# A fused RWKV layer and mixture of experts on one core: store before prefetch, zeros on two queues, and the first three steps in another order

## The chip, the cores and the metric

The kernel runs on one core of a Trainium2 chip. The metric is the device time of one execution in microseconds. The engines are TensorE (PE, with its weight loads PEld), VectorE (DVE), ScalarE (ACT), GpSimd (POOL) and SyncE (SP); each runs its own instruction stream in order and waits on semaphores. DMAs are issued by SP, ACT and POOL.

## What is computed

The input is x of 1 x 4096 x 256 (f32), the output the same shape. Cut to what matters:

```
x = x + layernorm(rwkv_layer(layernorm(x)))          # time mix, then channel mix
x = x + layernorm(moe(layernorm(x)))

rwkv_layer: k, v, r = W(mix of each row with the row before it)
            a, b = running sums over the 4096 rows, with a decay
            x += Wo (sigmoid(r) * (e1*a + e2*v) / (e1*b + e2))
            x += sigmoid(Wr mix) * Wv(relu(Wk mix)^2)
moe:        shared = geglu(x, w1s, w2s, w3s)
            idx    = argmax(x @ Wg)                  # 8 experts, each row goes to one
            out    = shared + geglu(x, W1[idx], W2[idx], W3[idx])
```

## The kernel before

Weights and activations are split into two f16 halves, "hi" (a rounded copy) and "lo" (the rest), and a product is three matmuls: hi hi, hi lo, lo hi. These are lines 365 to 367.

**Chunks.** The 4096 rows are cut into 16 chunks of 256. A software pipeline runs steps i = -1 to 17. In step i, chunk c0 = i goes through the time mix, c1 = i-1 through the channel mix, c2 = i-2 through shared experts and routing, and c3 = i-3 has its results stored. Steps -1 to 5 and 16, 17 are written out; those between are a hardware loop. Each engine has a function `step` with the order of its work written by hand, and it is this order that the change edits. A call does nothing when its chunk does not exist. `at_step(i, n)` holds only in the written-out step n.

**The head.** The kernel's own weights are nine pieces: 0 to 2 (k, v, r), 3 (fr), 4 (the gate), 5 (fk), 6 to 8 (w1s, w2s, w3s). SP loads a piece into a raw buffer (`load_own`, L273), ACT writes its hi half (`own_hi`, L672), DVE its lo half (`own_lo`, L998). The tables `OWN_HI`, `OWN_LO` and `OWN_LOADS` say in which step, and at which place `own(part)` of the step, each is done. Buffers are shared: piece 7 can be loaded only when the lo half of piece 5 is done. PE waits for six pieces before the channel mix of step 1 and for eight before the shared experts of step 2.

In a step DVE does in turn: the running maximum `tops`, `distances`, `own(3)`, the halo of the channel mix, the moments of the next chunk, `mix2` (L1043), `xf_lo` (L1235), `mix2_lo` (L1049), `kept` (L1072), two scans, `shared(0)` and `shared(1)` (L1228), den_old, num_old and den_now, `own(0)`, `gate`, the halo of the time mix (L1023), den_r, `num` (L1115), `mix0` for three matrices of the next chunk (L1033, two instructions each), where `divide` (a reciprocal, L1105) stands behind the second and `rw` (L1120) behind that, then the third, then `x3`, `own(1)`, and `x2` (L1127), which waits for PE's `output()` (L587).

ACT does in turn `own(0)`, the norm `xn2T`, `value`, `xf` (the normalized routed input), `above(0)` (L746), `xf_hi` (L767), `above(1)`, the copies `mix2_hi` (L774), `exps(0)`, `receptance`, `exps(1)` (L753), `own(1)`, `gelu(0)`, `gelu(1)` (L802), the norm of the next chunk (`ln0`, L700), the ReLUs and squares with `xnT` (L694) between them, `mix_hi`, `sh_hi`, `own(2)`, `gelu(2)`, `gelu(3)` and `ln2`. POOL does the differences, inverse standard deviations (`inverse0` to `inverse3`), the lo halves `mix_lo` and `sh_lo` (L1573), and the scatter of finished rows.

**The passage.** Finished rows of a chunk (normalized input, residual and shared output) are scattered by POOL with indirect DMAs (L1612) to `routed_rows` in DRAM, 128 rows of 3120 bytes each time, into the region of the row's expert. There are two buffers of rows; `x1_sum` (L1157) of chunk 15 writes the buffer from which chunk 13 is stored, so it waits for semaphore `scattered1`. In step 17 DVE ranks the last chunk's rows and writes `end_at`, the first free row of each expert. SP then runs three functions: `likely_slots` loads expert 0's split weights into both halves of `arena` (five DMAs of 1 MB, L315, L317, L321), `zeros_at_ends` writes a block of 128 zero rows behind each expert's region (eight DMAs, L300 and L301, each with a register load), and `first_slots` waits for all of these and loads the rows of slots 0 and 1 (L332, L333). After this 39 slots of 128 rows run, each through the weights of one expert, and the outputs are scattered to `out`.

Of the kernel before, what the change touches and what calls it, by code (L numbers as in the profile page):

```python
# [19 lines left out]
E = 8  # L20
# [25 lines left out]
def build(nc, a):  # L46
    ctx = ExitStack()
    with ctx:
# [147 lines left out]
        OWN_HI = {(-2, 0): (0, 3), (-1, 2): (3, 4), (0, 0): (4, 6), (0, 2): (6, 7), (1, 1): (7, 9)}  # L196
        OWN_LO = {(-2, 0): (0, 3), (-1, 1): (3, 4), (0, 1): (4, 6), (1, 3): (6, 7), (2, 3): (7, 8), (2, 0): (8, 9)}
# [69 lines left out]
        def _(sp):  # L267
# [27 lines left out]
            def zeros_at_ends():  # L295

                sp.wait_ge(S("end_at"), 1)
                sp.wait_ge(S("zero_row"), 1)
                for e in range(E):
                    at = sp.value_load(end_at[0:1, e:e + 1], min_val=0, max_val=E * REGION - P)  # L300
                    sp.dma_start(routed_rows[bass.ds(at, P)], zero_row).then_inc(S("zeroed"), 16)  # L301
# [7 lines left out]
            def likely_slots():  # L309

                for m in range(3):
                    sp.wait_ge(S(f"expert_lo{m}"), E)
                    sp.wait_ge(S(f"expert_out{m}"), 16 * (E - 1))
# [350 lines left out]
        def _(act):  # L664
# [57 lines left out]
            def step(i, p, h):  # L722
# [109 lines left out]

                def late_hi():
                    for e, m in late_piece(i, p, h):
                        expert_hi(e, m)
# [17 lines left out]
                own(0)  # L853
                xn2T_norm()
                value()
                if not at_step(i, NC + 1):
                    xf(c2, p)
                above(0)
                if not at_step(i, NC + 1):
                    xf_hi(c2)  # L860
                above(1)
                mix2_hi(1)
                mix2_hi(0)
                exps(0)
# [4 lines left out]
                if at_step(i, NC):  # L869
                    late_hi()  # L870
                gelu(1)
# [17 lines left out]
                sh_hi(0)  # L889
                if at_step(i, NC + 1):  # L890
                    gelu(2)
                mix_hi(1)
                sh_hi(1)
                if not at_step(i, NC):
                    late_hi()
                    early_hi()
# [6 lines left out]
                gelu(3)  # L903
# [77 lines left out]
        def _(dve):  # L981
# [239 lines left out]
            def step(i, p, h):  # L1221
# [47 lines left out]
                if on(i + 1) and not at_step(i, -1):  # L1269
                    ln0_moments(i + 1)  # L1270
                if on(c1):
                    mix2(c1, 1 - p)
                xf_lo()
# [14 lines left out]
                if on(c1):  # L1288
                    mix2_lo(c1, 1)
                    mix2_lo(c1, 0)  # L1290
                if on(c0):
# [19 lines left out]
                if on(i + 1):  # L1311
# [7 lines left out]
                if on(c0):  # L1319
                    rw(c0)  # L1320
                if on(i + 1):
# [391 lines left out]
```

## Time and profile before

| | |
|---|---|
| median of 3 runs | 1005.57 us (1005.17 to 1005.67) |
| profiled execution | 1008.09 us |
| its span, first to last instruction | 1006.1 us |
| mean granted TensorE clock | 0.972 of full speed |
| PE busy / DVE / ACT / POOL | 930.5 / 721.6 / 585.8 / 588.9 us |

The rows further down come from this one profiled execution; their times count from the start of its span. A timeline row gives start, length, engine, line, operation, out<-in with shapes, how many instructions were merged, and in brackets the idle time of the engine before it with what ended it.

### The profile page before, as it was taken

How to read it: one execution, taken by the hardware profiler on the slowest of the kernel's cores; microseconds unless marked ns; L12 is line 12 of the kernel's file. 1: busy time of each engine (PE TensorE's matmuls, PEld its weight loads, DVE VectorE, ACT ScalarE, POOL GpSimd, SP SyncE). 2: the span in 40 equal slices, each digit the busy share in tenths (PEclk: the TensorE clock that was granted, in tenths of full speed). 3: DMA queues.
4: the chain of work that ended last, by engine and by line, in shares of the span. 5: the costliest groups of instructions: out<-in, count | busy, mean ns of one | idle time of the engine just before them, and what ended most of it. 6: DMA issues, size and time to landing. Idle time of an engine off the chain costs nothing.

```text
span 1006.1 us, 27987 instructions
## 1 busy us (share of the span) xinstructions
PE 930.5 (92%) x9734; PEld 840.3 (84%) x9734; DVE 721.6 (72%) x1651; ACT 585.8 (58%) x1014; POOL 588.9 (59%) x800
## 2 busy tenths in 40 slices
PE   2377999999999999999999999779999999999994
PEld 2266888888888888888888878679999999999994
DVE  6888999999999999999999985524444444444442
ACT  4486777878878868868868755223333333333330
POOL 5446667767867866866866542434454555555553
PEclk9697999999999999999999999889999999999998
DMA  7112252351352252153162253935787778576510
GB/s 239 64 54 75 84 178 66 115 198 48 115 211 66 80 209 82 64 209 104 43 224 81 86 209 121 322 139 171 246 273 232 236 264 272 159 260 209 164 56 21
DMA packets 82089, 152.09 MB, mean 151 GB/s; under 512 B 5421, under 2 KB 62894, under 8 KB 76912
## 3 DMA queue, kind: packets, MB, share of 16 engines
q1 hardware_dynamic: 35104, 73.99, 21.5%
q10 hardware_dynamic: 42368, 60.38, 18.7%
q0 software_dynamic: 4560, 16.98, 4.4%
q8 instruction: 33, 0.54, 0.2%
q14 instruction: 24, 0.20, 0.1%
HBM read 183.59 MB, written 46.25 MB: 228 GB/s over the span
## 4 chain that ended last, share of the span: by engine, by line
PE 70%; DVE 8%; POOL 7%; issue 6%; ACT 3%; DMA 2%; ACTq 1%; SPq 1%; POOLq 0%; DVEq 0%
PE up L365 14%; PE up L367 14%; PE up L366 14%; PE yp L365 6%; PE yp L367 6%; PE yp L366 6%; PE yp L571 2%; PE yp L574 2%; PE yp L587 2%; PE tp L374 2%; DVE arena L1004 1%; POOL mix_s L1579 1%; DVE er L1105 1%; POOL routed_rows L1612 1%; POOL sh_s L1573 1%
## 5 line engine op out<-in xcount | busy, mean ns | idle before, releaser
L365 PE MATMUL up<-mix_s,arena 128*128 128x128 f16 x1248 | 213.4, 220 | 0.0
L366 PE MATMUL up<-mix_s,arena 128*128 128x128 f16 x1248 | 213.3, 220 | 0.0
L367 PE MATMUL up<-mix_s,arena 128*128 128x128 f16 x1248 | 213.3, 220 | 0.0
L365 PE MATMUL up<-xf_s,arena 128*128 128x256 f16 x512 | 140.6, 275 | 1.9 <-issue 1.9
L1678 POOL TENSOR_TENSOR kf_s<-ex,kf_s 128x512 f16<-128x512 f32 x78 | 90.1, 1156 | 87.9 <-ACT kf_s L964 87.8
L367 PE MATMUL up<-xf_s,arena 128*128 128x256 f16 x512 | 140.7, 275 | 0.0
L366 PE MATMUL up<-xf_s,arena 128*128 128x256 f16 x512 | 140.7, 275 | 0.0
L1445 DVE SCALAR_TENSOR_TENSOR ex<-up,ex 128x512 f32<-128x512 f32 x78 | 54.0, 692 | 105.8 <-ACT ex L958 105.6
L365 PEld LDWEIGHTS up<-mix_s,arena 128*128 128x128 f16 x1248 | 123.0, 99 | 1.0 <-DVE ex L1445 0.8
L366 PEld LDWEIGHTS up<-mix_s,arena 128*128 128x128 f16 x1248 | 123.0, 99 | 0.4
L367 PEld LDWEIGHTS up<-mix_s,arena 128*128 128x128 f16 x1248 | 123.0, 99 | 0.0
L958 ACT ACTIVATE ex<-up 128x512 f32<-128x512 f32 x78 | 46.0, 589 | 109.3 <-PE up L367 71.8
L1573 POOL TENSOR_TENSOR sh_s<-gu,sh_s 128x512 f16<-128x512 f32 x64 | 76.1, 1191 | 37.2 <-ACT sh_s L809 36.9
L964 ACT ACTIVATE kf_s<-ex 128x512 f16<-128x512 f32 x78 | 49.2, 630 | 77.9 <-DVE ex L1445 67.1
L365 PE MATMUL yp<-arena,kf_s 128*128 128x256 f16 x312 | 85.0, 273 | 1.0 <-issue 0.7
L367 PE MATMUL yp<-arena,kf_s 128*128 128x256 f16 x312 | 85.0, 273 | 0.0
L366 PE MATMUL yp<-arena,kf_s 128*128 128x256 f16 x312 | 85.0, 273 | 0.0
L1579 POOL TENSOR_TENSOR mix_s<-mixed,mix_s 128x512 f16<-128x512 f32 x48 | 57.9, 1220 | 41.6 <-ACT mix_s L816 41.6
L365 PE MATMUL yp<-arena,sh_s 128*128 128x256 f16 x256 | 70.8, 277 | 9.3 <-POOL sh_s L1573 9.3
L1526 POOL TENSOR_TENSOR delta<-xnT 128x512 f32<-128x512 f32 x16 | 24.0, 1498 | 80.8 <-DVE xnT L1023 80.8
L367 PE MATMUL yp<-arena,sh_s 128*128 128x256 f16 x256 | 70.8, 277 | 0.0
L366 PE MATMUL yp<-arena,sh_s 128*128 128x256 f16 x256 | 70.8, 277 | 0.0
(226 smaller groups left out, 2910.0 us busy)
## 6 DMA issues: line engine op xcount, KB each, us to landing
arena<-w_split ACTq DMA_DIRECT2D x113, 1024.0 KB
arena<-in_W SPq DMA_DIRECT2D x24, 1024.0 KB, 6.9
w_split<-arena SPq DMA_DIRECT2D x24, 1024.0 KB, 9.5
rows<-routed_rows ACTq DMA_DIRECT2D x39, 261.0 KB, 2.9
arena<-w_split SPq DMA_DIRECT2D x9, 1024.0 KB
normed<-routed_rows ACTq DMA_DIRECT2D x37, 128.0 KB, 2.5
x_in<-in_x SPq DMA_DIRECT2D x16, 256.0 KB, 2.8
x_res<-in_x SPq DMA_DIRECT2D x16, 256.0 KB, 2.8
```

Source lines behind the costliest of these rows:

```text
L365: pe.matmul(out, stat(0), mov(0), start=first, stop=False)
L366: pe.matmul(out, stat(0), mov(1), start=False, stop=False)
L367: return pe.matmul(out, stat(1), mov(0), start=False, stop=last)
L374: m = pe.transpose(bank[:, k, t * P:(t + 1) * P], src[:, t, k * P:(k + 1) * P], ident[:])
L571: pe.matmul(yp[1][:, 0, :], kf[:, f, 0:P], w_fv[:, f, :], start=(f == 0), stop=(f == FT - 1))
L958: act.activation(slot_g[q], up[2 * q][:].rearrange("p k n -> p (k n)"), ACT.Gelu, scale=1 / WS).then_inc(S("slot_gelu"), 1)
L964: act.activation(slot_h[b][:, 0, q * FT // 2:(q + 1) * FT // 2, :], slot_g[q].rearrange("p (f n) -> p f n", n=P), ACT.Copy).then_inc(S("sl ...
L1445: dve.scalar_tensor_tensor(out=slot_g[q], in0=up[2 * q + 1][:].rearrange("p k n -> p (k n)"), scalar=HS / WS, in1=slot_g[q], op0=ALU.mult, ...
L1526: pool.tensor_tensor(out[:], x[:, :, 1:CH + 1], x[:, :, 0:CH], ALU.subtract).then_inc(S(done), 1)
L1573: pool.tensor_tensor(sh_s[:, 1, 2 * g:2 * g + 2, :], gu[g % GUS][:], sh_s[:, 0, 2 * g:2 * g + 2, :], ALU.subtract).then_inc(S("sh_lo"), 1)
L1579: pool.tensor_tensor(mix_s[m][:, 1], mixed[m][:], mix_s[m][:, 0], ALU.subtract).then_inc(S("mix_lo"), 1)
L1678: pool.tensor_tensor(hs[:, 1], slot_g[q].rearrange("p (f n) -> p f n", n=P), hs[:, 0], ALU.subtract).then_inc(S("slot_h_lo"), 1)
```

## The change

In the tables, hi halves of pieces 7 and 8 go from place 1 to place 2 of step 1; lo halves of pieces 4 and 5 go from step 0 to place 3 of step 1, and that of piece 6 from there to a new place 4 behind `mix2_lo`. In step 0, DVE runs `divide` and `rw` ahead of the first two mixes. In step 1, ACT runs `above(1)` behind the `mix2_hi` copies. In step 2, ACT runs `xf` ahead of `xn2T` and `xf_hi` ahead of `value`, and DVE runs `xf_lo` ahead of `mix2`. In the passage, SP's prefetch waits for the stores of the odd chunks up to 13, SP writes zeros for experts 0 to 3 only, and ACT writes those of 4 to 7 in step 17, two behind `gelu(0)` and two behind `sh_hi(0)`; in step 17 `gelu(3)` also moves ahead of `sh_hi(2)`.

```diff
--- before.py
+++ after.py
@@ -193,8 +193,8 @@
         N_OWN = len(pieces)
         NEEDS_KVR, NEEDS_FFN, NEEDS_SHARED = 3, 6, 8
 
-        OWN_HI = {(-2, 0): (0, 3), (-1, 2): (3, 4), (0, 0): (4, 6), (0, 2): (6, 7), (1, 1): (7, 9)}
-        OWN_LO = {(-2, 0): (0, 3), (-1, 1): (3, 4), (0, 1): (4, 6), (1, 3): (6, 7), (2, 3): (7, 8), (2, 0): (8, 9)}
+        OWN_HI = {(-2, 0): (0, 3), (-1, 2): (3, 4), (0, 0): (4, 6), (0, 2): (6, 7), (1, 2): (7, 9)}
+        OWN_LO = {(-2, 0): (0, 3), (-1, 1): (3, 4), (1, 3): (4, 6), (1, 4): (6, 7), (2, 3): (7, 8), (2, 0): (8, 9)}
         OWN_LOADS = {(-1, 0): (4, 6), (0, 0): (6, 7), (0, 1): (8, 9), (1, 1): (7, 8)}
 
         OWN_BUFFER = [0, 1, 2, 4, 0, 1, 3, 1, 4]
@@ -296,7 +296,7 @@
 
                 sp.wait_ge(S("end_at"), 1)
                 sp.wait_ge(S("zero_row"), 1)
-                for e in range(E):
+                for e in range(E // 2):
                     at = sp.value_load(end_at[0:1, e:e + 1], min_val=0, max_val=E * REGION - P)
                     sp.dma_start(routed_rows[bass.ds(at, P)], zero_row).then_inc(S("zeroed"), 16)
 
@@ -308,6 +308,7 @@
 
             def likely_slots():
 
+                sp.wait_ge(S("scattered1"), 16 * TT * (NC // 2 - 1))
                 for m in range(3):
                     sp.wait_ge(S(f"expert_lo{m}"), E)
                     sp.wait_ge(S(f"expert_out{m}"), 16 * (E - 1))
@@ -830,6 +831,13 @@
                     for n in own_pieces(OWN_HI, i, part):
                         own_hi(n)
 
+                def zeros_at_end(e):
+                    if at_step(i, NC + 1):
+                        act.wait_ge(S("end_at"), 1)
+                        act.wait_ge(S("zero_row"), 1)
+                        at = act.value_load(end_at[0:1, e:e + 1], min_val=0, max_val=E * REGION - P)
+                        act.dma_start(routed_rows[bass.ds(at, P)], zero_row).then_inc(S("zeroed"), 16)
+
                 def late_hi():
                     for e, m in late_piece(i, p, h):
                         expert_hi(e, m)
@@ -851,16 +859,23 @@
 
                 last = at_step(i, NC) or at_step(i, NC + 1)
                 own(0)
+                if at_step(i, 2):
+                    xf(c2, p)
                 xn2T_norm()
+                if at_step(i, 2):
+                    xf_hi(c2)
                 value()
-                if not at_step(i, NC + 1):
+                if not (at_step(i, NC + 1) or at_step(i, 2)):
                     xf(c2, p)
                 above(0)
-                if not at_step(i, NC + 1):
+                if not (at_step(i, NC + 1) or at_step(i, 2)):
                     xf_hi(c2)
-                above(1)
+                if not at_step(i, 1):
+                    above(1)
                 mix2_hi(1)
                 mix2_hi(0)
+                if at_step(i, 1):
+                    above(1)
                 exps(0)
                 receptance()
                 exps(1)
@@ -868,6 +883,8 @@
                 gelu(0)
                 if at_step(i, NC):
                     late_hi()
+                zeros_at_end(E // 2)
+                zeros_at_end(E // 2 + 1)
                 gelu(1)
                 if not at_step(i, -1):
                     ln0(i + 1, 1 - p)
@@ -887,10 +904,14 @@
                     early_hi()
                 mix_hi(0)
                 sh_hi(0)
+                zeros_at_end(E // 2 + 2)
+                zeros_at_end(E // 2 + 3)
                 if at_step(i, NC + 1):
                     gelu(2)
                 mix_hi(1)
                 sh_hi(1)
+                if at_step(i, NC + 1):
+                    gelu(3)
                 if not at_step(i, NC):
                     late_hi()
                     early_hi()
@@ -900,7 +921,8 @@
                     gelu(2)
                 if last:
                     sh_hi(2)
-                gelu(3)
+                if not at_step(i, NC + 1):
+                    gelu(3)
                 exp_table()
                 if not last:
                     sh_hi(2)
@@ -1268,9 +1290,12 @@
                     distances(c0)
                 if on(i + 1) and not at_step(i, -1):
                     ln0_moments(i + 1)
+                if at_step(i, 2):
+                    xf_lo()
                 if on(c1):
                     mix2(c1, 1 - p)
-                xf_lo()
+                if not at_step(i, 2):
+                    xf_lo()
                 if at_step(i, NC + 1):
                     gate(c2)
                     placing(c2, p, h - 1)
@@ -1288,6 +1313,7 @@
                 if on(c1):
                     mix2_lo(c1, 1)
                     mix2_lo(c1, 0)
+                own(4)
                 if on(c0):
                     kept(c0)
                     scan_b(c0)
@@ -1308,7 +1334,7 @@
                 if on(c0):
                     den_r(c0)
                     num(c0)
-                if on(i + 1):
+                if on(i + 1) and not at_step(i, 0):
                     mix0(i + 1, 1 - p, 0)
                     mix0(i + 1, 1 - p, 1)
                 if on(c0):
@@ -1318,6 +1344,9 @@
                     early_lo(NC + 1, 1, h)
                 if on(c0):
                     rw(c0)
+                if at_step(i, 0):
+                    mix0(i + 1, 1 - p, 0)
+                    mix0(i + 1, 1 - p, 1)
                 if on(i + 1):
                     mix0(i + 1, 1 - p, 2)
                     carry(i + 1)
```

## Rows read from the trace of the kernel before

**Rows 1.** The page, busy tenths in 40 slices of the span, engine PE.

```profile
PE   2377999999999999999999999779999999999994
```

**Rows 2.** Windows: stretch, its length, busy by engine, granted clock, DMA share, GB/s.

```profile
94.00:110.00 16.00, 16.00 (x118) 14.29 (x117) 13.30 (x25) 10.77 (x20) 6.16 (x8) 1.00 0.46 149
...
629.00:647.60 18.60, 12.22 (x102) 9.36 (x101) 7.43 (x27) 4.11 (x8) 6.42 (x11) 0.82 0.98 332
...
648.60:661.00 12.40, 10.58 (x96) 9.01 (x93) 9.52 (x27) 3.98 (x7) 7.23 (x7) 1.00 0.88 343
```

**Rows 3.** Timeline of DVE in step 0: mixes, reciprocal, split of piece 5.

```profile
35.36 1.66 DVE L1033 SCALAR_TENSOR_TENSOR mixed<-delta,vec,xnT 128x256 f32<-128x256 f32 x4
...
36.95 3.34 DVE L1105 RECIPROCAL er<-er 128x512 f32<-128x512 f32 x1
...
41.88 2.28 DVE L998 SCALAR_TENSOR_TENSOR w_fk<-arena,w_fk 128x2048 f16<-128x2048 f32 x1
```

**Rows 4.** Chain that ended last, the head: start, length, what.

```profile
41.16 3.77 PE yp L587 x8
...
58.20 3.60 ACT arena L672 x2
```

**Rows 5.** Timeline of DVE, steps 1 and 2: kept, halo, xf_lo, shared.

```profile
56.81 0.69 DVE L1072 TENSOR_TENSOR dist<-ex,val 128x512 f32<-128x512 f32 x1 [0.17 <-ACT ex L753]
...
65.36 0.17 DVE L1023 COPY xnT<-xnT 128x2 f32<-128x2 f32 x1 [2.51 <-ACT xnT L694]
...
87.38 0.69 DVE L1235 TENSOR_TENSOR xf_s<-tp,xf_s 128x512 f16<-128x512 f32 x1
...
97.80 0.69 DVE L1228 SCALAR_TENSOR_TENSOR gu<-up,gu 128x512 f32<-128x512 f32 x1 [2.56 <-PE up L367]
```

**Rows 6.** Timeline of POOL, step 2: the same power without and with a split on DVE.

```profile
80.74 0.69 POOL L1492 TENSOR_TENSOR inv<-inv,neg_half 128x2 f32<-128x2 f32 x1
...
88.14 4.48 POOL L1503 TENSOR_TENSOR inv<-inv,neg_half 128x2 f32<-128x2 f32 x1
```

**Rows 7.** Timeline of ACT, step 2: xf_hi and the first gelu.

```profile
86.57 0.58 ACT L767 ACTIVATE xf_s<-tp 128x512 f16<-128x512 f32 x1
...
93.48 0.60 ACT L802 ACTIVATE gu<-up 128x512 f32<-128x512 f32 x1
```

**Rows 8.** Timeline of PE, step 2: first matmul on the split routed input.

```profile
88.16 0.37 PE L365 MATMUL up<-xf_s,arena 128*128 128x256 f16 x1 [1.92 <-issue]
```

**Rows 9.** Chain that ended last, the passage: start, length, what.

```profile
629.25 8.10 DMA routed_rows<-rows,row_of
...
648.78 0.72 SPq L300
...
658.82 3.66 DMA routed_rows<-ex
```

**Rows 10.** Line L1612, stores issued from 100 to 620 us.

```profile
DMA to landing us min/median/max: 3.1/3.4/3.6
```

**Rows 11.** Windows of 2 us in the passage, columns as in rows 2.

```profile
638.00:640.00 2.00, 0.96 (x5) 0.71 (x6) 1.97 (x3) 0.00 (x0) 2.00 (x2) 0.50 1.08 437
...
644.00:646.00 2.00, 1.89 (x27) 1.49 (x26) 0.69 (x1) 0.97 (x2) 0.00 (x0) 1.00 1.10 351
...
654.00:656.00 2.00, 2.00 (x20) 1.79 (x19) 1.90 (x6) 0.74 (x2) 1.16 (x1) 1.00 0.99 390
...
660.00:662.00 2.00, 0.84 (x8) 0.77 (x9) 0.00 (x0) 0.00 (x0) 1.85 (x2) 1.00 0.37 148
```

**Rows 12.** Timeline of SP, the passage: first prefetch issues, the eight zeros.

```profile
625.98 1.90 SPq L315 DMA_DIRECT2D arena<-w_split  x2
...
649.97 9.18 SPq L301 DMA_DIRECT2D routed_rows<-ex  x8
```

**Rows 13.** Timeline of DVE, the passage: the last x1 sum.

```profile
637.48 1.78 DVE L1157 SCALAR_TENSOR_TENSOR rows<-gate_r,inv,x_res 128x256 f32<-128x256 f32 x2 [5.20 <-DMA routed_rows<-rows,row_of]
```

**Rows 14.** Timeline of POOL, the passage: the last shared half.

```profile
659.95 1.15 POOL L1573 TENSOR_TENSOR sh_s<-gu,sh_s 128x512 f16<-128x512 f32 x1 [1.38 <-ACT sh_s L809]
```

## The prediction

> **What bounds the kernel now.** I read the page's 40 slices first. TensorE (PE) is at 9 tenths from the fifth slice to the end but for two dips: the first four slices (the head, up to 100 us) and the two around 630 to 680 us (the passage from the chunk loop to the slots) [rows 1]. The change edits nothing outside these two. A window shows where the head ends: PE is busy for all of 94 to 110 us [rows 2]. Time won before that should reach the end whole, since behind it PE runs one queue of work in a fixed order. So I followed the chain of waits in both dips, and the timelines of DVE, ACT and POOL where it crosses them. Differences below 0.2% of this kernel's time, 2 us, can't be told from no change.
>
> **Head, step 0: the division goes ahead of two mixes.** On DVE the four mix instructions of chunk 1 take 1.66 us; the reciprocal (3.34 us) starts only behind them; then come the product `rw` and, on PE, eight matmuls of 3.77 us, behind which DVE builds `x2` [rows 3, 4]. All of it is the chain. With the mixes behind `rw`, the reciprocal starts at 35.36 instead of 36.95: **-1.6 us** at `x2`. The mixes are hidden by PE's 3.77 us, which also cover the third mix and the carry (about 1.1 us). The same stretch has held the split of piece 5, 2.28 us on DVE; together they would be 5 us under a cover of 3.8, so the change moves that split as well. Nobody is late: the mixes start at about 39.4, and after ACT's and POOL's halves PE finds the first near 42, while `output()` holds it until 43.3.
>
> **Head, step 1: the own halves.** Before, ACT rounds pieces 7 and 8 (3.60 us) straight behind the second exponential, and the norm of the next chunk, the ReLUs and `xnT` queue behind it; DVE then idles 2.51 us for `xnT` before the halo that leads to den_r, num, the mixes and the division [rows 4, 5]. The rounding moves behind mix 2, into a stretch where ACT waits for inverse1 anyway, so it costs nothing; if that cover were gone, it would be 3.6 us on ln2. What is late next is DVE. Worked in times of before less 1.6: mix2 ends at 52.5, `mix2_lo` needs ACT's two copies, which the change puts ahead of `above(1)`, and ends at 53.9. Piece 6 now runs there (`own(4)`), 2.28 us, to 56.1. ACT's exponentials move by only 1.0, as two copies now precede `above(1)`, and are ready at 55.8. So `kept`, which started when they were there, goes from 56.81 to 56.1, -0.7, and with the idle 2.51 gone the halo comes 3.2 us early (65.36 to 62.1), where `xnT` is ready by 61. Pieces 4 and 5 take piece 6's old place behind `distances`, the same 2.28 us, hidden as before by `xn2T`. SP waits for piece 5's half before it loads `w2s` (and x_res behind that), 5 us later than now; both are used from 70 us on. Step 1: **-1.65 us** more, -3.25 so far.
>
> A row speaks for caution here. While DVE runs the splits, one small POOL power takes 4.48 us in place of 0.69 [rows 6]. `own(4)` falls on POOL's `inverse0`, which ACT's next norm waits for. I work it out: POOL's last two steps slip to 57.0, and ACT comes free at 57.2, so there is 0.2 us in hand, and a further 1.1 us before `xnT` would hold DVE; one more such stretch on POOL is part of rival B. The Trainium skill, "SBUF — State Buffer", section "Who interferes with whom", says that a VectorE instruction with two SBUF inputs locks out a GpSimd instruction that reads SBUF, wholly and not in part. By that rule POOL's remaining work starts only when the split ends; this trace agrees (4.48 against 0.69 us).
>
> **Head, step 2: the routed input's split.** PE idles 1.92 us from the end of the transposes (86.24) until `xf_lo` is there; `xf_hi` starts at 86.57 and `xf_lo`, kept back by mix2, at 87.38 [rows 5, 7, 8]. PE's transposes stay where they are, so ACT can copy only from 86.27: `xf_lo` ends near 87.6, **-0.5 us**. The price is on ACT: `value` and the eight `above` now wait behind `xf_hi`, and the exponentials come 2.1 us later. gelu(0) then ends at 96.1 and not at 94.1 [rows 7]. Two things cover this: DVE idles 2.56 us before its second `shared` [rows 5], and PE wants that bank only at 97.0. So it costs nothing, with 0.9 us in hand. Head in all: **-3.75 us**.
>
> **Passage.** Before, the indirect store of chunk 13's rows, issued at 629.25, lands 8.10 us later; of the stores before this passage the longest takes 3.6 [rows 9, 10]. In front of it SP has issued its prefetch (from 625.98), and the 16 DMA engines are full (shares of 1.0 and more) [rows 11, 12]. DVE idles 5.20 us until this landing, and the `x1` sum begins the chain to `end_at`, which releases SP's zeros at 648.78 [rows 9, 13]. With the prefetch behind the store, it lands at about 632.8, and `end_at` comes 4.7 us earlier, near 644 (a little more, if PE's clock does not fall in the shorter wait). SP's wait holds back nothing else, as only prefetch, zeros and first slots stand behind it.
>
> The next bound is the zeros. SP needs 9.18 us for eight issues; the last lands 3.66 us later, and then come row loads and slot 0 [rows 9, 12]. Two queues of four would be through in about 5 us, so by issue alone the zeros would land 9 us earlier. But during those issues the engines are at 0.99, with 390 GB/s, in the best window [rows 11], and at 0.88 over the whole stretch [rows 2]: they are nearly full already. The prefetch, moved 6.8 us back, is now in front of the zeros. From 633.7 on, the engines owe the prefetch (5 x 1024 KB), chunk 14's rows (2 x 390), the zeros (8 x 390) and the last chunk's expert input (0.27 MB): 9.5 MB in sum. The prefetch halves go at 350 GB/s (window 644 to 646): 4.19 MB, 12.0 us. The rest, 5.3 MB, goes at about 395, near the best zeros window: 13.4 us. The data end at 659.1. Before, the share of 0.37 in 660 to 662 puts the end of the data near 660.6, and the landing comes at 662.48, 1.9 us later [rows 9, 11]. So the landing is at 661.0: **-1.5 us**. Bounds: everything at 350 gives 660.8 + 1.9 = 662.7, a loss of 0.2; the prefetch and the rest at the averages of their old stretches, 332 and 343 GB/s [rows 2], take 15.8 and 12.4 us, a loss of 1.3; everything at 437, the best row [rows 11], gives a gain of 5.2. I take the middle one because it uses each transfer's own rate. The Trainium skill, "DMA: Bandwidth & Descriptors", section "Issuing engines are not separate DMA queues", says that transfers issued from several engines run on the same 16 DMA engines and that only the sequencer's issue time is saved. By that rule the second queue gives nothing here once the engines are full, and the trace agrees with 0.88 to 0.99.
>
> ACT pays for its four zeros: each is a register load, a wait and an issue, 9.18/8 = 1.15 us or more, so gelu(1) comes 0.8 us and gelu(2) 1.6 us late against the shifted schedule; the third gelu, brought forward, gives this back. POOL's last half of the shared experts ended at 661.1 [rows 14]; it should end near 656, some 6 us ahead of slot 0's rows, so ACT's loss stays covered. If a DMA issue blocked ACT for longer than that, it would be on the path.
>
> **Sum.** -3.75 - 1.5 = -5.25 us. The profiled execution took 1008.09 us (span 1006.1), 2.5 above the median of the runs, 1005.57; I take the sum off the median: **1000.3 us**.
>
> **Rivals.** A: the passage is not bound by bytes: what I priced at 395 and 350 goes at 437, and the gain is 5.2: 996.6. For it speaks that SP's issue left gaps between zeros; against, that the prefetch halves alone go at 351 GB/s with the engines full [rows 11]. Chance 0.17. B: the head's slim margins (0.2 and 0.9 us) fail: POOL's inverse0 slips by one more split, 2.3 us, and the halo with it by 1.1; ACT's late exponentials put 1.5 on step 2. The head gives 1.15 and the kernel 1002.9. Chance 0.14. C: one of the passage's two slow bounds holds, 0.2 to 1.3 lost: 1002.0 to 1003.1. For it speaks that these are measured averages; against, that they hold SP's pauses. Chance 0.15. D, slower: prefetch, zeros and stores from three queues interfere and the mean rate falls. The loss exceeds the head's 3.75 plus 2 when the data end after 666.4, that is when 9.5 MB need over 32.7 us, under 291 GB/s; the averages before are 332 and 343. At 280 it gives 1008.8. Chance 0.04. That the zeros' second queue does nothing is in the forecast already.
>
> The forecast keeps 0.50. The range runs from 996.0 (A) to 1003.4 (B and C, with 0.3 for the spread of the runs); D and the tails are outside. Faster by over 0.2% is all but D and the worse half of B: 0.90; the same 0.06; slower 0.04.
>
> **What would show it.** In the profile after: `x2` of chunk 0 near 43.4; DVE's halo of step 1 near 62 with no idle on ACT; shared_gate(0) of step 2 near 84.4, after 1.4 us of idle; chunk 13's store landing within 3.6 us; DMA share at 1 without a pause from about 630 to 655 (shifted by the head); the last zero landing only 5 us earlier than before in all, and ACT's gelus ahead of need. It is wrong if the DMA pauses return between prefetch and zeros (A), if `xnT` or the exponentials release DVE in the head (B), or if the last zero lands later than 660 (C, D).

## The result and the profile after

The changed kernel takes **1000.77 us** (median of 5 runs, 999.14 to 1001.62) against 1005.57 us (1003.99 to 1006.72) of the kernel before: ratio 0.9952, 95% interval 0.9939 to 0.9964. In a second set of runs, beside the last experiments, its median was 1002.13 us against 1005.25 us: ratio 0.9968, 0.9957 to 0.9979. It is faster by 3 to 5 us; 1000.3 was forecast, between 996.0 and 1003.4. The profiled execution took 1001.62 us, its span 999.7 us (1006.1 before), at a granted clock of 0.98 (0.972).

The page after, busy tenths of PE in 40 slices, the answer to [rows 1], and the granted clock:

```profile
PE   2477999999999999999999999869999999999994
...
PEclk9699999999999999999999999989999999999998
```

The two dips are still there: the second slice has gained a tenth in the head; in the passage the first slice of the dip has gained one and the second has lost one.

**Step 0.** Timelines of DVE and POOL after, against [rows 3]:

```profile
34.92 3.34 DVE L1127 RECIPROCAL er<-er 128x512 f32<-128x512 f32 x1
...
38.90 3.36 DVE L1055 SCALAR_TENSOR_TENSOR mixed<-delta,vec,xnT 128x256 f32<-128x256 f32 x6
42.18 1.12 DVE L1076 COPY state<-state 128x6 f32<-128x6 f32 x1
43.22 0.86 DVE L1149 SCALAR_TENSOR_TENSOR x<-normed,spread,yp 128x256 f32<-128x256 f32 x2
...
40.52 3.87 POOL L1608 TENSOR_TENSOR mix_s<-mixed,mix_s 128x512 f16<-128x512 f32 x3 [6.07 <-ACT mix_s L817]
```

The reciprocal starts 2.0 us earlier, but `x2` only 1.7, of which 0.44 is an earlier start of everything. `x2` no longer waits for PE: it follows the `carry`, a copy of six columns that took 1.12 us while POOL ran `mix_lo` (0.17 us in the same place before). The sixth mix, ahead of it, took 1.38 us, the other five 0.48 each.

**Step 1.** Timelines of DVE, POOL and ACT after, against [rows 5]:

```profile
53.72 2.29 DVE L1020 SCALAR_TENSOR_TENSOR arena<-arena 128x2048 f16<-128x2048 f32 x1
55.92 0.69 DVE L1094 TENSOR_TENSOR dist<-ex,val 128x512 f32<-128x512 f32 x1
...
61.61 0.54 DVE L1045 COPY xnT<-xnT 128x2 f32<-128x2 f32 x1 [0.62 <-ACT xnT L695]
...
53.94 2.62 POOL L1532 TENSOR_TENSOR inv<-inv,neg_half 128x2 f32<-128x2 f32 x1
...
57.94 1.09 ACT L701 ACTIVATE normed<-x_in,inv 128x256 f32<-128x256 f32 x2 [0.88 <-POOL inv L1536]
```

The first row is `own(4)`. It falls on POOL's power of `inverse0` (2.62 us), ACT's norm waits 0.88 us for POOL and DVE 0.62 us for `xnT`: rival B's mechanism, in part. The halo still comes 3.75 us earlier than in [rows 5].

**Step 2.** Timelines of PE and DVE after, against [rows 8] and the last row of [rows 5]:

```profile
83.56 0.27 PE L366 MATMUL up<-xf_s,arena 128*128 128x256 f16 x1 [1.46 <-issue]
91.87 0.27 PE L366 MATMUL up<-mix_s,w_fk 128*128 128x256 f16 x1 [1.17 <-ACT gu L803]
...
92.58 1.25 DVE L1250 SCALAR_TENSOR_TENSOR gu<-up,gu 128x512 f32<-128x512 f32 x2
```

PE idles 1.46 us for the low half (1.92 before). New is that PE waits 1.17 us for ACT's late `gelu`, and that DVE no longer idles between its two `shared`. PE is also early because of its clock; windows of after, columns as in [rows 2]:

```profile
78.00:94.00 16.00, 13.28 (x110) 10.68 (x111) 15.33 (x24) 13.62 (x25) 10.48 (x15) 0.89 0.24 82
597.70:600.60 2.90, 2.88 (x14) 2.32 (x15) 1.73 (x5) 0.66 (x3) 1.04 (x1) 0.50 0.19 64
660.40:666.00 5.60, 5.58 (x39) 4.80 (x40) 0.85 (x2) 1.26 (x3) 1.14 (x2) 0.53 0.21 50
```

In 78 to 94 us the granted clock is 0.89; before it was 0.57 there, so mostly the lower of its two levels, 1.2 and not 2.4 GHz. The second row is a stretch of step 16, where nothing was edited: 2.9 us at 1.2 GHz, where the profile before has a clock of 1.00. The third is slot 0's start.

**Passage.** The chain that ended last, after, against [rows 9], and PE's first instruction of slot 0:

```profile
625.37 3.15 DMA routed_rows<-rows,row_of
...
639.17 0.90 SPq L300
...
646.70 10.59 DMA routed_rows<-ex
```
```profile
660.42 0.66 PE L401 MATMUL tp<-ident,normed 128*128 128x128 f32 x2 [5.96 <-DMA normed<-routed_rows]
```

Chunk 13's store lands after 3.15 us instead of 8.10, and SP starts its zeros 9.6 us earlier, but the last zero needs 10.59 us to land (3.66 before) and lands at 657.3 instead of 662.5. The 2-us windows show why:

```profile
636.00:638.00 2.00, 1.87 (x27) 1.48 (x28) 1.20 (x10) 0.68 (x2) 0.56 (x1) 1.00 1.03 410
...
652.00:654.00 2.00, 1.72 (x17) 1.51 (x17) 0.00 (x0) 0.00 (x0) 1.54 (x3) 1.00 1.05 403
654.00:656.00 2.00, 0.46 (x5) 0.17 (x2) 0.00 (x0) 0.00 (x0) 0.67 (x1) 1.00 0.67 251
```

The share of the DMA engines is 1.0 or more from 630 to 654: the data end near 655, and the zeros land 1.9 us behind them. PE has finished the shared experts by 654.5 and idles 5.96 us (2.39 before) until slot 0.

### The profile page after: what moved, and what is told of

It is laid out like the page before. It is cut to its first block, busy times and chain, and to the rows that moved or that the text cites. A ratio compares the mean times of both kernels' runs of the same rounds, so it can differ in the third digit from the quotient of the medians.

```text
span 999.7 us, 27993 instructions
## 1 busy us (share of the span) xinstructions
PE 924.4 (92%) x9734; PEld 836.7 (84%) x9734; DVE 725.1 (73%) x1651; ACT 586.2 (59%) x1014; POOL 591.2 (59%) x800
## 4 chain that ended last, share of the span: by engine, by line
PE 64%; DVE 11%; POOL 8%; issue 7%; ACTq 4%; DMA 3%; ACT 3%; SPq 1%; POOLq 0%; DVEq 0%
PE up L366 12%; PE up L368 12%; PE up L367 12%; PE yp L366 6%; PE yp L368 6%; PE yp L367 6%; PE yp L572 2%; PE yp L575 2%; PE tp L375 2%; ACTq L940 2%; PE yp L588 2%; DVE arena L1026 2%; POOL mix_s L1608 1%; DVE er L1127 1%; POOL routed_rows L1641 1%
## 5 line engine op out<-in xcount | busy, mean ns | idle before, releaser
L366 PE MATMUL up<-mix_s,w_fk 128*128 128x256 f16 x256 | 69.8, 273 | 1.2 <-ACT gu L803 1.2
```

The source lines that it names most:

```text
L366: pe.matmul(out, stat(0), mov(0), start=first, stop=False)
```

## Experiments

Each of the twelve experiments has one profile; with those of the kernels before and after that makes fourteen. The table gives, against the profile before, by how much a stretch was shorter (-) or longer: step 0 from the halo of chunk 1 to `x2` of chunk 0, steps 1 and 2 from `x2` to `x2`, step 16 from `x2` of chunk 15 to ACT's last tanh, the passage from there to slot 0's first transpose, then to slot 4's. Each is a difference of starts in the timelines. "PE idle" is that ahead of slot 0, "clock" the granted one in 78 to 94 us.

| kernel | step 0 | step 1 | step 2 | clock | step 16 | passage | PE idle | slots |
|---|---|---|---|---|---|---|---|---|
| before | 0 | 0 | 0 | 0.57 | 0 | 0 | 2.39 | 0 |
| after | -1.29 | -1.67 | -1.27 | 0.89 | +1.50 | -1.38 | 5.96 | -1.28 |
| after, again | -1.29 | -1.55 | -2.32 | 0.89 | +1.41 | -1.11 | 5.36 | -1.46 |
| head only | -1.29 | -1.62 | -2.22 | 0.89 | 0 | +1.01 | 1.02 | -2.73 |
| passage only | -0.09 | 0 | -1.00 | 0.79 | +1.52 | -2.06 | 3.70 | -0.95 |
| one queue | -1.29 | -1.50 | -2.33 | 0.89 | 0 | -0.26 | 7.59 | -2.06 |
| prefetch in front | -1.28 | -1.67 | -2.60 | 0.89 | 0 | +0.61 | 2.11 | -3.09 |
| division alone | +1.96 | 0 | -1.10 | 0.79 | 0 | -0.28 | 2.78 | -2.15 |
| mixes first | 0 | -1.59 | -1.25 | 0.89 | 0 | -1.16 | 5.86 | -1.20 |
| step 2 as before | -1.29 | -1.66 | -1.00 | 0.79 | 0 | -1.45 | 5.62 | -1.14 |
| above first | -1.29 | -1.68 | -1.83 | 0.81 | +1.59 | -2.08 | 3.98 | -0.90 |
| short zeros | -1.29 | -1.66 | -0.79 | 0.69 | 0 | -6.14 | 0 | +4.80 |
| rest in the gap | -1.28 | -1.67 | -2.61 | 0.89 | 0 | -4.15 | 3.76 | -2.16 |
| rest by SP | -1.29 | -1.68 | -2.11 | 0.89 | +1.47 | -6.51 | 0 | -2.84 |

### Each half of the change alone

Head only: the changed kernel with the passage as before (with these lines the two further zeros of ACT and the place of `gelu(3)`).

```diff
-                for e in range(E // 2):
+                for e in range(E):
...
-                sp.wait_ge(S("scattered1"), 16 * TT * (NC // 2 - 1))
...
-                zeros_at_end(E // 2)
-                zeros_at_end(E // 2 + 1)
```

> Keeps the head's three edits, undoes the passage's three. Theory (head 3.75 us by DVE and ACT, passage 1.5 us by bytes): about 1001.8 us, 3.8 under the kernel before. Rival (the head's gain is mostly TensorE's clock in one profile, the passage gives most): above 1003.5. Rival (the passage's edits give nothing or lose): within 0.5 us of the changed kernel, 1000.8.

Measured: 1001.6 us (7 runs) against 1005.03, ratio 0.996 (0.9945 to 0.9974).

Passage only: the kernel before with those edits made, and nothing else.

```diff
-                for e in range(E):
+                for e in range(E // 2):
...
+                sp.wait_ge(S("scattered1"), 16 * TT * (NC // 2 - 1))
...
+                zeros_at_end(E // 2)
+                zeros_at_end(E // 2 + 1)
```

> Keeps the passage's three edits, undoes the head's. Theory: 1.0 to 1.5 us under the kernel before, about 1004.3. Rival (the passage is not bound by bytes): 5 us under it, 1000.5. Rival (gain comes only from the head): no difference.

Measured: 1005.26 us (12 runs) against 1005.03, ratio 1.0003 (0.9991 to 1.0016). The head carries the whole gain that can be measured; no run undoes the edits of step 1 one by one. The passage gives no measurable gain: its interval reaches from 0.9 us gained to 1.6 lost, which leaves out the 1.5 us of the forecast.

### Two queues or one, prefetch behind or in front

One queue: the changed kernel with all eight zeros on SP. Prefetch in front: the changed kernel without SP's wait.

```diff
-                for e in range(E // 2):
+                for e in range(E):
...
-                zeros_at_end(E // 2)
-                zeros_at_end(E // 2 + 1)
```

> The changed kernel with all eight zero blocks issued by SP again, the prefetch still behind the stores. Theory (bytes bind): SP's eight issues end some 9 to 10 us after the end rows are known, before the engines have moved the data in front of them, so within 0.5 us of the changed kernel, 1000.8. Rival (the second queue is what gives the gain): the last zero lands 2 us or more later, about 1003.

```diff
             def likely_slots():
 
-                sp.wait_ge(S("scattered1"), 16 * TT * (NC // 2 - 1))
```

> The changed kernel without SP's wait for the stored rows, so the prefetch lies in front of the last stores again, as before; the zeros stay on two queues. From the last step's tanh to slot 0 the profiles so far took 43.5 to 43.8 us with both edits of the passage (and no loss to the clock ahead), 44.8 with the prefetch's edit alone, 44.8 to 46.1 with neither. Theory of the prediction (the prefetch's place is the whole gain, the second queue gives nothing): 44.8 to 46.1 here, 1001.5 to 1002.5. Rival (the second queue gives the 1.2 us that lie between 43.6 and 44.8): about 43.9 to 44.8 here, 1000.5 to 1001.5.

Measured: one queue 1000.09 us, ratio 0.9955 (0.9939 to 0.9972); prefetch in front 1001.06 us, ratio 0.9966 (0.9953 to 0.9979), where the changed kernel beside it had 0.9968. In the runs' times neither edit shows. In the profiles the passage took 45.65 us with the second queue alone, 44.78 with the prefetch alone, 44.8 to 46.1 with neither, and 43.0 to 43.9 with both. So the second queue gives nothing by itself and about 1 us once the prefetch is out of the way of the stores: the theory of the forecast and its rival each held in one case. Each single edit has only one profile.

Then the column "slots". In the seven profiles with the prefetch behind the store and the zeros whole, PE is through with the shared experts early and idles 3.7 to 7.6 us for slot 0, which then starts at 1.2 GHz; where the prefetch is in front, PE idles 1.0 to 2.8 us. PE's first row of slot 0 with the prefetch in front, and its window, for comparison with the third window of after:

```profile
661.86 0.41 PE L400 MATMUL tp<-ident,normed 128*128 128x128 f32 x2 [2.11 <-DMA normed<-routed_rows]
```
```profile
661.90:667.90 6.00, 5.50 (x80) 5.08 (x81) 0.88 (x3) 1.96 (x4) 1.92 (x2) 1.00 0.38 110
```

80 PE instructions in 6 us at a clock of 1.00, against 39 in 5.6 us at 0.53. Passage and slots together are -2.4 to -3.0 with both edits, and -1.7 to -2.5 with the prefetch in front, if the profile before is left out, which had a clock of 0.61 at the same place after its 2.39 us of idle. On average the passage is 2.0 us shorter with both edits and the slots are 1.5 longer: what the passage wins, a start of the slots at 1.2 GHz mostly takes back. What lowers the clock there isn't settled by these runs: it fell after 2.39 us of idle in the profile before, and stayed at 1.00 after 2.11 us here; in rest in the gap, further down, slot 0 still starts at 2.4 GHz after 3.76 us.

### Step 0: the two parts of one edit

Division alone: the kernel before, with this edit only. Mixes first: the changed kernel with it undone.

```diff
-                if on(i + 1):
+                if on(i + 1) and not at_step(i, 0):
                     mix0(i + 1, 1 - p, 0)
                     mix0(i + 1, 1 - p, 1)
...
+                if at_step(i, 0):
+                    mix0(i + 1, 1 - p, 0)
+                    mix0(i + 1, 1 - p, 1)
```

> The kernel before with one step of the change only: in step 0 the division of the attention stands ahead of the next chunk's two mixes on VectorE. The own halves stay where they were, so behind PE's y matmuls VectorE has the own weight split (2.28), the mixes (1.66) and the carry in front of x2 instead of waiting for PE. Theory (the 1.3 us that all four profiles with the head's change lost at x2 of step 0 are the division's, and the moved own halves are what keeps it): the y matmuls start some 1.7 us earlier, but end after 3.8 us while VectorE needs about 5 us for split, mixes and carry, so x2 comes only about 0.3 to 0.7 us earlier than before, net of the start. Rival (the division is all of it): x2 comes 1.3 us earlier here too. On the whole time 1005.0 to 1004.3, no difference that can be measured; the verdict is read from x2 of step 0.

> The changed kernel, but in step 0 the two mixes stand ahead of the division again; the own halves stay moved on. With the run of the division alone (x2 1.66 later) it tells how the two halves of the step work together. Theory (neither half gives anything by itself, since x2 waits for PE's y matmuls as long as the division stands behind the mixes): x2 of step 0 at 0.0 net of the start, up to 0.2 either way, where the changed kernel has -1.3; the rest of the head as changed, so 1001.5 to 1002.5. Rival (the moved own halves bring the gain and the division nothing): x2 0.8 to 1.3 early here too, 1000 to 1001.

Measured: division alone 1005.99 us (12 runs), ratio 1.001 (0.9998 to 1.0023), and `x2` of step 0 **1.96 us later**, so both expectations fell. Mixes first 1002.67 us (7 runs), ratio 0.9974 (0.9959 to 0.999), `x2` at 0.00 as its theory said. Timelines of DVE and POOL, division alone:

```profile
42.32 1.12 DVE L1054 COPY state<-state 128x6 f32<-128x6 f32 x1
...
43.44 3.25 DVE L998 SCALAR_TENSOR_TENSOR w_fk<-arena,w_fk 128x2048 f16<-128x2048 f32 x1
46.61 0.86 DVE L1127 SCALAR_TENSOR_TENSOR x<-normed,spread,yp 128x256 f32<-128x256 f32 x2
...
40.66 3.88 POOL L1583 TENSOR_TENSOR mix_s<-mixed,mix_s 128x512 f16<-128x512 f32 x3 [6.07 <-ACT mix_s L816]
```

I had counted split, mixes and carry at their old lengths, 5 us under a cover of 3.75. Beside POOL's `mix_lo`, which the edit moves there, the six mixes take 3.35 us instead of 2.5, the carry 1.12 instead of 0.17 and the split 3.25 instead of 2.28. In the other kernel:

```profile
45.33 0.87 DVE L1149 SCALAR_TENSOR_TENSOR x<-normed,spread,yp 128x256 f32<-128x256 f32 x2 [3.06 <-PE yp L588]
```

With the split gone and the division late, DVE just idles 3.06 us for PE. The division alone costs 1.96, the moved split alone gives 0.00, both together give 1.29.

### Step 2

Step 2 as before: the changed kernel with both routed splits in their old places. Above first: only ACT's `xf_hi` back.

```diff
-                if at_step(i, 2):
-                    xf(c2, p)
                 xn2T_norm()
-                if at_step(i, 2):
-                    xf_hi(c2)
...
-                if at_step(i, 2):
-                    xf_lo()
                 if on(c1):
                     mix2(c1, 1 - p)
-                if not at_step(i, 2):
-                    xf_lo()
+                xf_lo()
```

> The changed kernel with step 2's order as before (both splits of the routed input behind the mixes and the gates, on VectorE and on ScalarE). Theory of the prediction's sum: step 2 was worth 0.5 us, so 1001.3 against 1000.8. Theory from the trace after (PE's granted clock, 0.57 in 78 to 94 us before and 0.89 after, came back because PE was given work earlier): the clock stays low for longer, PE's work of step 2 takes 1 to 2 us more, and the time is 1001.8 to 1002.8. Rival: the clock goes its own way from run to run (0.79 in that stretch in the run with the passage alone, where step 2 is the kernel's before); then the granted clock in 78 to 94 us comes out anywhere between 0.57 and 0.89 and the time between 1000.3 and 1002.

```diff
-                if at_step(i, 2):
-                    xf_hi(c2)
                 value()
...
-                if not (at_step(i, NC + 1) or at_step(i, 2)):
+                if not at_step(i, NC + 1):
                     xf_hi(c2)
```

> The changed kernel, but in step 2 ScalarE takes the first half of the gate's exponentials ahead of the high half of the routed input, as before; VectorE's part of step 2 stays as changed. Theory: the exponentials end some 1 us earlier, ScalarE's gelu no longer holds PE for the 1.17 us that the trace after shows behind shared_gate(0), but the low half of the routed input comes 0.3 to 0.5 us later; in sum 0 to 0.7 us under the changed kernel: 1000.1 to 1000.8. Rival (what holds PE in step 2 is the routed input's halves and nothing behind them): 0.4 us over it, 1001.2.

Measured: step 2 as before 1002.34 us (11 runs), ratio 0.9966 (0.9956 to 0.9977); above first 1001.3 us, ratio 0.9964 (0.9951 to 0.9977). The three profiles other than the first that have step 2 as before all show -1.00 to -1.10 at a clock of 0.79, so the 0.57 of the profile before was its own. Nine profiles with the new order show -0.79 to -2.61, six of them -2.1 to -2.6. For step 2 as before the time is the one that the theory from the trace gave; its clock of 0.79 fits the rival as well. The order of step 2 is worth about the difference of the two middles, -2.2 and -1.0 (the zero of the profile before counted): some 1.2 us, not 0.5. Timelines of PE and DVE, step 2 as before, show where that comes from:

```profile
84.73 0.27 PE L366 MATMUL up<-xf_s,arena 128*128 128x256 f16 x1 [2.51 <-issue]
...
93.38 0.69 DVE L1246 SCALAR_TENSOR_TENSOR gu<-up,gu 128x512 f32<-128x512 f32 x1 [1.57 <-PE up L368]
```

With the old order PE's first matmul on the low half comes 12.67 us after step 1's `x2`, as in the profile before, though the clock is higher: DVE still has the mixes in front of it, and PE idles 2.51 us. In the changed kernel it comes 11.48 us after `x2`. Later in the step DVE idled 2.56 us for PE between its two `shared` in the profile before and 1.47 to 1.57 in the other three with the old order; with the new order it doesn't idle there in any profile.

What splits the nine profiles is not the clock: after and after again both have 0.89 and differ by 1.05 us. It is DVE's second scan. Timelines of DVE and POOL, after and then after again:

```profile
90.33 2.33 DVE L1106 TENSOR_TENSOR_SCAN state<-ex,state,dist 128x256 f32<-128x256 f32 x2
...
90.36 1.75 POOL L1597 TENSOR_TENSOR mixed<-ex,val 128x512 f32<-128x512 f32 x1
```
```profile
90.11 1.36 DVE L1106 TENSOR_TENSOR_SCAN state<-ex,state,dist 128x256 f32<-128x256 f32 x2
...
91.42 1.27 POOL L1597 TENSOR_TENSOR mixed<-ex,val 128x512 f32<-128x512 f32 x1
```

In the three profiles with -0.79 to -1.27 POOL's product starts 0.03 us after the scan has started, and the scan takes 2.33 us; in the six with -2.1 to -2.6 it starts 1.3 to 1.7 us after that, and the scan takes 1.36 or 1.37.

Above first did what its theory said on the engines: PE's wait behind shared_gate(0) fell from 1.17 to 0.36 us, and the low half came 0.5 us later, net of the start. But the clock was 0.81, the stretch has -1.83, no better than the middle, and 1001.3 is the rival's number.

### Fewer bytes ahead of the slots

If the passage is bound by bytes, the remedy is fewer bytes. In short zeros, the zeros ahead of the slots cover only the routed input's columns and the id, 130 KB instead of 390 KB each; SP writes the other columns behind the slots' loads, and the slots' loads of those columns wait for that.

```diff
-                    sp.dma_start(routed_rows[bass.ds(at, P)], zero_row).then_inc(S("zeroed"), 16)
+                    sp.dma_start(routed_rows[bass.ds(at, P), ID:ROW], zero_row[:, ID:ROW]).then_inc(S("zeroed"), 16)
...
                     first_slots()
+                    other_zeros()
...
+                        act.wait_ge(S("zeroed_rest"), 16 * E)
```

> The changed kernel, but the eight zero blocks before slot 0 write only the expert's input and the row's number (1040 of 3120 bytes a row); the other 2080 bytes are zeroed behind the first row loads, and ScalarE waits for them before it loads slot 0's rest. Theory (bytes bind): 2.13 MB less in front of slot 0, at about 400 GB/s 5.3 us; the landing comes 5 us earlier, where the shared experts' last matmuls are the next bound, so 4 to 5 us under the changed kernel, about 996. Rival (issue or the landing's fixed time binds): no difference, 1000.8.

Measured: 996.93 us, ratio 0.9908 (0.9895 to 0.9921). Its profile is of the slowest of six runs (1003.42 us; the others had 995.9 to 998.9). It has slot 0 10 us ahead of before, and loses 4.8 us of that by slot 4. Chain of waits and timeline of ACT:

```profile
668.40 4.36 DMA routed_rows<-ex
```
```profile
673.51 0.35 ACTq L1001 DMA_DIRECT2D rows<-routed_rows  x1
673.91 0.38 ACT L979 ACTIVATE mix_s<-tp 128x256 f16<-128x256 f32 x1 [7.69 <-issue]
```

ACT, in order, waits at the end of slot 0 for the other zeros, and its copies for the next slots queue behind that wait. Two remedies. Rest in the gap writes the other columns ahead of the slots' loads, four blocks by SP and four by ACT in its idle time (the edit against short zeros; ACT's four lines are left out):

```diff
                     zeros_at_ends()
+                    other_zeros()
                     first_slots()
-                    other_zeros()
```

> The changed kernel, but the zeros ahead of the slots cover only the columns that the slots' input is read from and the id; the zeros of the other columns are issued behind them, four by SP ahead of the slots' loads and four by ScalarE in its idle time ahead of slot 0, and only the loads of the slots' other columns wait for them. The run with short zeros first and all others by SP behind the slots' loads had its slots 5 us earlier at the start and then lost 7.5 us, as ScalarE waited at the end of slot 0 for zeros that landed at 672.8 us. Theory (bytes ahead of slot 0 are what the passage costs; the loss was that wait): the others land by 659, ScalarE does not wait, and slot 0 starts 4 to 5 us ahead of the changed kernel's: 995.5 to 997, on the profile's own trace 5 us ahead at the slots and still 4 to 5 ahead at the end. Rival (with the others in the gap the DMA engines hold back the slots' input as before): slot 0 starts at most 2 us ahead, 999 to 1000.

Measured: 999.29 us (995.2 to 1000.98, 6 runs), ratio 0.9939 (0.9918 to 0.9959). In the profile slot 0 starts 4.0 and 4.6 us ahead of the changed kernel's two, as expected, but a part of that was won ahead of the last tanh: the passage itself is 2.8 to 3.0 us shorter. And the median is the rival's number: two of six runs had 995.2 to 995.3, the profiled one among them, four 999.2 to 1001.0, at mean clocks of 0.982 and of 0.976 to 0.977. Why the clock differs stays open. Rest by SP keeps the order of short zeros, but SP itself loads the other columns of slots 0 and 1 (against short zeros; ACT's part is left out):

```diff
                     other_zeros()
+                    sp.wait_ge(S("zeroed_rest"), 16 * E)
+                    sp.wait_ge(S("scattered_rest"), 16 * TT * 2)
+                    for n in range(2):
+                        at = sp.value_load(slot_row[0:1, n:n + 1], min_val=0, max_val=E * REGION - P)
+                        sp.dma_start(slot_rest[n], routed_rows[bass.ds(at, P), 0:OFF + 1]).then_inc(S(f"slot_rest_in{n}"), 16)
```

> The kernel with short zeros first, and all zeros of the other columns by SP behind the slots' loads, changed in one place: SP itself loads the other columns of slots 0 and 1 behind those zeros, so ScalarE no longer waits for them at the end of slot 0, but at slot 2. Theory (the 7.5 us that that kernel's profile lost at slots 1 and 2 are ScalarE's wait, with the next slots' loads queued behind it): slot 0 as early as there (10 us ahead of the kernel before), and at most 4 of the 7.5 us lost, to VectorE's sum of slot 0, which needs those columns at some 676 us: 993 to 997, and 3 to 6 us under the changed kernel's run beside it. Rival (the loss is the chip's, as six other runs of that kernel without a profile had 995.9 to 998.9): the same time as there, 996 to 998, with the loss still in the profile.

Measured: **994.77 us** (994.06 to 996.59, 5 runs), ratio 0.9898 (0.9884 to 0.9912): 10.5 us under the kernel before, 7.4 under the changed kernel beside it. Timelines of SP and DVE:

```profile
670.57 1.48 SPq L370 DMA_DIRECT2D rows<-routed_rows  x2
...
675.07 0.42 DVE L1495 SCALAR_TENSOR_TENSOR normed<-yp,rows 128x256 f32<-128x256 f32 x1 [2.95 <-DMA rows<-routed_rows]
```

The theory held: DVE waits 2.95 us there, ACT no longer waits, and the slots keep their lead. The gain is more than the 3 to 6 us that it gave.

This is also the test of the bytes. Eight blocks times 260 KB are 2.13 MB less ahead of the slots, at 395 GB/s 5.4 us. SP's timeline and the chain in rest by SP, then SP's timeline after:

```profile
640.67 5.06 SPq L301 DMA_DIRECT2D routed_rows<-ex  x4
...
645.43 6.67 DMA routed_rows<-ex
```
```profile
640.54 6.50 SPq L301 DMA_DIRECT2D routed_rows<-ex  x4
```

From SP's first zero to the landing of the last one that slot 0 waits for are 11.4 us, and 16.8 in the profile after (to 657.3): 5.3 less. The passage is 5.1 to 5.4 us shorter than in the two profiles of the changed kernel, but it can't shrink much further: PE no longer idles ahead of slot 0.

### The changed kernel again

The edit is none; it ran beside the last four as their measure.

> The changed kernel itself, as the measure for the other kernels on this chip, and for how often its two losses to the clock come. Theory (step 16's stretch at 1.2 GHz and the length of the slow stretch at slot 0 are chance of the run, not of the change): 999 to 1002; x2 of step 0 1.2 to 1.4 us early net of the start, the two steps 2.8 to 3.0, and in 589 to 606 us a granted clock of 0.90 or 1.00, either. Rival (the change itself sets the lower clock in step 16): 0.90 there again.

Measured: 1002.13 us (999.04 to 1004.41, 12 runs), ratio 0.9968 (0.9957 to 0.9979). Steps 0 and 1 as in the first profile; step 2 gains 1.05 us more, by the scan. Step 16 lost 1.4 us again, at 0.90, as the rival had it. But passage only lost it too, without the head, and step 2 as before and mixes first, with the passage and most of the head, did not. Of the nine profiles with both edits of the passage five lost it, of the other five none. Whether those edits have a part in it, though they act only in step 17, stays open; if so, this too takes back what the passage wins.

## Why the prediction came out as it did, step by step

**Step 0 (-1.6): mis-sized, -1.29.** The division did move by one pair of mixes. The step that failed is "PE's 3.77 us, which also cover the third mix and the carry (about 1.1 us)": with the first two mixes that was 2.8 us, and it took 4.3, from 38.90 to 43.22. The last mix and the carry had been priced from a place where POOL was idle, and now lie beside its `mix_lo`. The Trainium skill, "SBUF — State Buffer", section "Who interferes with whom", says that a copy on VectorE can take the port pair shared with GpSimd, and that whoever issues first holds it for the whole instruction. The trace agrees, with 1.12 against 0.17 us; I had used the section for step 1 and not here. That the split had to move as well was right, more than the text knew: without it the edit costs 1.96 us.

**Step 1 (-1.65): held**, at -1.50 to -1.68 in eleven profiles. The margin did not: POOL was late, ACT waited 0.88 and DVE 0.62 us. It came out even because the second scan, no longer beside POOL's product, took 1.37 us there instead of 2.34, which was in no sum.

**Step 2 (-0.5): mis-sized, about -1.2.** The row forecast came: 1.46 us of idle where 1.4 was said. But the sum held PE's clock as it was, at 0.57. At the 0.79 to 0.89 of most other profiles PE's transposes are done earlier, the old order still keeps the low half back (12.67 us after `x2`, 11.48 with the new order), and the new one ends DVE's wait for PE, which the sum counted only as cover. "So it costs nothing, with 0.9 us in hand" failed as well: PE, faster, wanted `gelu`'s bank before ACT had it and waited 1.17 us. The scan beside POOL's product, 0.97 us, then decides between -1.27 and -2.32 for one and the same kernel; no term of the sum had it.

**Passage (-1.5): the bytes were right, the worth was not.** Store, rates (362 GB/s in 630 to 642 us and 396 in 642 to 655, for 350 and 395), end of data and landing came as worked out: the last zero 5.2 us earlier, of which 3.9 was there at the last tanh already. Two steps failed. That the second queue gives nothing holds only while the prefetch is in front; behind the stores it is worth about 1 us in the profiles. The Trainium skill, "DMA: Bandwidth & Descriptors", section "Issuing engines are not separate DMA queues", which I took for the whole answer, leaves just that time of issue to be saved. And the sum takes the passage's gain whole to the end, as "time won before that should reach the end whole" does the head's; it failed at the passage's own end, where PE idles longer ahead of slot 0 and the slots start at 1.2 GHz. In the runs' times nothing is left of it that can be measured.

**The sum (-5.25).** Head -1.29, -1.6 and -1.2, in all -4.1, and the passage next to nothing; measured were -4.8 and -3.1 in two sets of runs, and -3.4 for the head alone. The forecast's total was near by luck in part: step 2 gave more and the passage less than said. Taking the sum off the median was right: the profile before had the lowest clocks of all fourteen in step 2 and the longest slots but one, and every other kernel with step 2 as before gained 1.0 there without an edit.

**The rivals.** A (no byte bound) is out: taking bytes away gave what their rate says, 5.3 us for 5.4. B happened in both of its places, and was paid for by the scan in step 1 and by the end of DVE's wait in step 2. C did not come at the landing. D did not come.

## What to carry to other kernels

Price a moved instruction beside its new neighbours: a copy of six columns and a split each grew by 1 us because their new place lay beside GpSimd's work, a scan shrank by 1 us where it came away from it, and one half of an edit alone can lose what the pair gains. Where a transfer is bound by bytes, order and queues give little: ask which bytes are needed first (here a third of each zero row), and let the engine that has nothing behind it wait for the rest. Time won ahead of a stage counts only if TensorE doesn't idle it away: in seven profiles here the next stage then came in at the lower clock.

## What the runs showed of the hardware that was not expected

The granted clock makes stretches of the same code differ: step 2 in its old order took 1.0 to 1.1 us less in three profiles than in the first, and step 16 lost 1.4 to 1.6 us to 1.2 GHz in five of fourteen profiles, with no edit in that step. Two profiles of one kernel differ by 1 us in one instruction pair, a scan of 1.36 or 2.33 us, by whether GpSimd's product started 1.31 or 0.03 us after it. Runs of one kernel spread by 2.5 to 7.5 us. An indirect store among five loads of 1 MB, the first three issued ahead of it, took 7.9 to 8.1 us, and 3.1 to 3.4 with the loads behind it.
